# A four-layer graph network: edge rows projected in the first sort, padded item tables, node bounds found by wide matmuls

## The diff under test

The host hands over the edge features turned (`edges_t`, 14.4 MB). During the first sort TensorE multiplies them with the first 64 rows of the message weights, and ScalarE puts the products and the neighbour's id into the table `recp`, from which the `ep` round now gathers; layer 2 adds these rows and has no projection any more. The bounds of each list are searched: a matmul picks, for each of 25 tiles of nodes, the partition's row in which a node begins, and VectorE counts the entries below it. The item tables of layer 1 have 16 columns for 14 items, and the small tile `place` lies in PSUM.

```diff
+EB = 40
+NEB = J // EB
+UNITS = J // 8
+STAGES = 2
+LOADS = ((0, 1), (1, 3), (3, 6), (6, NEB))
...
@@ sort_keys: tensor (scalar has edges.keep in the same places)
                 if first:
+                    for i in range(AHEAD):
+                        edges.project(nc, pe, i)
                     pe.wait_ge(consts, 1)
                 for m, (c, t, at) in enumerate(swaps):
                     pe.wait_ge(step, at)
                     for g in range(4):
                         last = nc.tensor.transpose(turn_ps[m % 2][:, g * P:(g + 1) * P], c[:, g * P:(g + 1) * P], K.ident[:, :])
                     last.then_inc(turned, 1)
+                    if first:
+                        for i in units_after(m):
+                            edges.project(nc, pe, i)
...
+    def load(self, K, sp):
+        sp.dma_start(self.others[:, :], K.a["others"].rearrange("(p j) -> p j", p=P)).then_inc(self.listed, 16)
...
+        cols = EB // 2 * P
+        for (b0, b1), landed in zip(LOADS, self.fetched):
+            sp.dma_start(self.at[:, b0:b1, :].rearrange("p b c -> p (b c)"), K.a["edges_t"][:, b0 * cols:b1 * cols]).then_inc(landed, 16)
+
+    def project(self, nc, pe, i):
+        b, r = i // 5, i % 5
...
+        if i >= 4:
+            pe.wait_ge(self.kept, i - 3)
+        for k in range(4):
+            c = r * 4 + k
+            last = nc.tensor.matmul(self.banks[i % 4][:, k * P:(k + 1) * P], self.at[:, b, c * P:(c + 1) * P], self.W[:, :],
+                                    start=True, stop=True)
+        last.then_inc(self.projected, 1)
+
+    def keep(self, nc, act, i, table):
+        b, r = i // 5, i % 5
+        s = b % STAGES
...
+        if r == 0:
+            if b >= STAGES:
+                act.wait_ge(self.stored[s], b // STAGES * 16)
+            nc.scalar.copy(self.stage[:, s, :, D], self.others[:, b * EB:(b + 1) * EB])
+        act.wait_ge(self.projected, i + 1)
+        nc.scalar.copy(self.stage[:, s, r * 8:(r + 1) * 8, 0:D].bitcast(F32),
+                       self.banks[i % 4][:, :].rearrange("p (j d) -> p j d", d=D)).then_inc(self.kept, 1)
+        if r == 4:
+            act.wait_ge(self.kept, i + 1)
+            act.dma_start(table.rearrange("(p j) d -> p j d", p=P)[:, b * EB:(b + 1) * EB, :],
+                          self.stage[:, s]).then_inc(self.stored[s], 16)
+
+AHEAD = 20
+
+def units_after(m):
+    return range(AHEAD + (UNITS - AHEAD) * m // 14, AHEAD + (UNITS - AHEAD) * (m + 1) // 14)
...
@@ list_setup, vector
-                with dve.Fori(0, NBLK // 2) as it:
-                    for s in range(2):
-                        dve.wait_ge(used, it * 2 + s + 1)
-                        js = bass.ds((it * 2 + s) * TB, TB)
-                        v.tensor_tensor(one_hi[:, s], hi[:, js].unsqueeze(2).to_broadcast([P, TB, HI]),
-                                        K.iot[:, 0:HI].unsqueeze(1).to_broadcast([P, TB, HI]), ALU.is_equal)
-                        v.tensor_tensor(one_lo[:, s], lo[:, js].unsqueeze(2).to_broadcast([P, TB, LO]),
-                                        K.iot[:, 0:LO].unsqueeze(1).to_broadcast([P, TB, LO]), ALU.is_equal).then_inc(hot, 1)
...
+                for w, n in groups:
+                    ws = slice(w * P, (w + n) * P)
+                    v.tensor_scalar(past[:, ws], K.iot[:, ws], f[:, 1:2], None, ALU.is_gt)
+                    v.drain()
+                    v.scalar_tensor_tensor(held[:, ws], K.iot[:, ws], f[:, 0:1], past[:, ws], ALU.is_gt, ALU.subtract).then_inc(hot, 1)
+                for t, (w, n) in enumerate(groups):
+                    dve.wait_ge(fetched, t + 1)
+                    v.tensor_tensor(inside[:, t % 2, 0:n], rows[t % 2][:, 0:n, 0:J],
+                                    limit[:, w:w + n].unsqueeze(2).to_broadcast([P, n, J]), ALU.is_gt)
+                    v.tensor_copy(start[:, w:w + n], rows[t % 2][:, 0:n, J])
+                    v.drain().then_inc(counted, 1)
+                    v.tensor_reduce(count[:, w:w + n], inside[:, t % 2, 0:n], AX.X, ALU.add)
...
@@ list_setup, tensor: the 440 histogram matmuls are gone
+                for t, (w, n) in enumerate(groups):
+                    pe.wait_ge(hot, t + 1)
+                    if t >= 2:
+                        pe.wait_ge(counted, t - 1)
+                    for i in range(n):
+                        last = nc.tensor.matmul(rows[t % 2][:, i, 0:J + 1], held[:, (w + i) * P:(w + i + 1) * P], turned[:, :],
+                                                start=True, stop=True)
+                    last.then_inc(fetched, 1)
...
@@ edge_gathers
-                        out=ring.rows[:, s, j, :], out_offset=None, in_=K.a["rec_d"],
+                        out=ring.rows[:, s, j, :], out_offset=None, in_=K.recp,
@@ layer1_sums
-        place = ph.sb("place", [P, 2, IB, WIN])
+        place = ph.ps("place", (P, 512))[:, 0:2 * IB * WIN].rearrange("p (b i w) -> p b i w", b=2, i=IB)
+        ranks = ph.ps("ranks", (P, 512))[:, 0:WIN]
...
-                        slots = values(nc, K.item_slot[0:1, bass.ds(n * IB, IB)], mybir.EngineType.PE, IB - 1)
+                        slots = values(nc, K.item_slot[0:1, bass.ds(n, 1), 0:IB].rearrange("p b i -> p (b i)"), mybir.EngineType.PE, IB - 1)
...
@@ layer2_gather: the whole tensor program and the copies of scalar are gone
-                    v.tensor_tensor(by_entry(mix[:, :, 1:]), by_entry(mix[:, :, 1:]), proj[:, s, c0:c0 + n], ALU.add)
+                    dve.wait_ge(fetched[s], (b // RING + 1) * 16)
+                    v.tensor_tensor(by_entry(mix[:, :, 1:]), by_entry(mix[:, :, 1:]),
+                                    u[:, s, c0:c0 + n, 0:D].bitcast(F32), ALU.add)
```

More of the change, by code:

```diff
@@ L44 @@
 ITEMS = IB * BODIES
+IBW = 16
 R0 = 36
@@ L110, in build @@
         K.co_parts = sb("co_parts", [P, 8])
-        K.item_out = sb("item_out", [1, ITEMS], I32)
+        K.item_out = sb("item_out", [1, BODIES, IBW], I32)
         K.body_w = sb("body_w", [1, BODIES], I32)
-        K.item_slot = sb("item_slot", [1, ITEMS], I32)
+        K.item_slot = sb("item_slot", [1, BODIES, IBW], I32)
         K.item_first = sb("item_first", [1, BODIES], I32)
@@ L118, in build @@
         K.iot = sb("iot", [P, NP])
-        K.lower = sb("lower", [NP // 64, NP // 64])
         K.sums0 = dram("sums0", (L, D))
@@ L123, in build @@
         K.rowsd = dram("rowsd", (P, J, RE), I32)
+        K.recp = dram("recp", (L, RE), I32)
         K.pairs = dram("pairs", (SORT_L,), I32)
@@ L129, in build @@
         K.g1 = dram("g1", (P, J, D + 1))
-        sort_keys(K, "s", K.a["nodess"], K.by_src.key, first=True)
-        layer0_pass(K)
-        layer0_finish(K)
+        with Phase(K, "front") as K.front:
+            K.front.stage = K.front.sb("stage", [P, STAGES, EB, RE], I32)
+            sort_keys(K, "s", K.a["nodess"], K.by_src.key, first=True)
+            layer0_pass(K)
+            layer0_finish(K)
         with Phase(K, "ep") as ph:
@@ L242, in sort_keys @@
         turn_ps = [ph.ps(f"turn{i}") for i in range(2)]
-        loaded, consts, cleared, step, turned, swapped, done_, stored, blank, zeroed = ph.sems(
-            "loaded", "consts", "cleared", "step", "turned", "swapped", "done", "stored", "blank", "zeroed")
+        loaded, step, turned, swapped, done_, stored = ph.sems("loaded", "step", "turned", "swapped", "done", "stored")
+        if first:
+            consts, cleared, blank, zeroed = ph.sems("consts", "cleared", "blank", "zeroed")
         swaps = []
+        if first:
+            edges = K.edges = EdgeTable(K, ph, K.front)
         with Step(nc, pool_ahead=not first) as block:
@@ L251, in _ @@
                     nc.gpsimd.iota(K.cid[:, :], [[1, W]], base=KEY_ONE, channel_multiplier=W)
+                    edges.clear(nc, pool)
                     nc.gpsimd.memset(K.x[:, NT - 1, :], 0.0).then_inc(cleared, 1)
@@ L259, in _ @@
                     nc.gpsimd.iota(K.iot[:, :], [[1, NP]], base=0, channel_multiplier=0, allow_small_or_imprecise_dtypes=True)
[L260 to L264, removed]
             @block.vector
@@ L339, in _ @@
                     last.then_inc(turned, 1)
+                    if first:
+                        for i in units_after(m):
+                            edges.project(nc, pe, i)
             @block.scalar
             def _(act):
+                if first:
+                    for i in range(AHEAD):
+                        edges.keep(nc, act, i, K.recp)
                 for m, (c, t, at) in enumerate(() if alone else swaps):
@@ L353, in _ @@
                 if first:
+                    edges.load(K, sp)
                     sp.dma_start(K.x[:, 0:NT - 1, :], K.a["x"][0:(NT - 1) * P, :].rearrange("(w p) d -> p w d", p=P)).then_inc(stored, 16)
@@ L368, in _, with __init__, clear, wait_stored @@
                     sp.wait_ge(zeroed, 64)
+class EdgeTable:
+    def __init__(self, K, ph, outer):
+        self.at = ph.sb("at", [P, NEB, EB // 2 * P])
+        self.W = ph.sb("W", [P, 2 * D])
+        self.others = ph.sb("others", [P, J], I32)
```

(182 more changed lines are left out.)

11 lines of the change are left out of this document (removed).

## The program it belongs to

```python
edge_index = jnp.stack([src, dst])
h = jnp.maximum(_layernorm(x), 0.0)
x = x + _L0_gnn_ref(h, edge_index, edge_attr_32, ...)   # segment sum, max, mean of edge_attr_32 by src, then a dense net
h = jnp.maximum(_layernorm(x), 0.0)
x = x + _L1_gnn_ref(h, edge_index, ...)                 # attention with 8 heads, softmax over the edges of a dst
h = jnp.maximum(_layernorm(x), 0.0)
x = x + _L2_gnn_ref(h, edge_attr_64, ..., src, dst)     # messages:
#   msg_in = concatenate([edge_emb, sender_emb, receiver_emb]); h = silu(msg_in @ W1_msg + b1_msg)
#   edge_messages = h @ W2_msg + b2_msg, segment mean by dst, then an update of the node
h = jnp.maximum(_layernorm(x), 0.0)
x = x + _L3_gnn_ref(h, edge_index, edge_weight, ...)    # similarity-weighted sums by src
```

## The kernel as it stood

| what | before |
|---|---|
| median of 3 runs | 3682.18 us (3675.3 to 3687.49) |
| the profiled execution | 3677.1 us, span 3675.4 us |
| busy: PE / DVE / ACT / POOL | 1102.1 / 1378.1 / 577.8 / 2320.8 us |
| gathers `l0g`, `l1g`, `ep`, `l2g`, `l3g`, mean of one | 1095, 961, 1101, 944, 944 ns |
| granted TensorE clock | 1.00 from 0 to 600 us, 0.50 from about 920 us on |
| bytes moved by DMA | 225.39 MB; mean 61 GB/s, fastest of 40 slices 116 GB/s |
| a store of 1452 KB to `rowsd`, issue to landing | 5.9 us |

### Its profile

The page is one execution under the profiler, slowest core; times in us unless marked ns, Lnnn a source line. Parts: engine busy times, 40 slices in busy tenths (PEclk is TensorE's granted clock), DMA queues, the critical chain, the costliest instruction groups (busy, mean ns, idle before and its releaser), DMA issues. The chain is left out here.

```text
span 3675.4 us, 19087 instructions
## 1 busy us (share of the span) xinstructions
PE 1102.1 (30%) x5260; PEld 896.6 (24%) x5261; DVE 1378.1 (37%) x1998; ACT 577.8 (16%) x589; POOL 2320.8 (63%) x2341
## 2 busy tenths in 40 slices
PE   0111200014000000247777785364565450000001
PEld 0111200013000000126666674253454330000001
DVE  7777741113850000363333312043243332435343
ACT  0000041111000000110000011244444331112110
POOL 0287877750777777377777770577777417777772
PEclk9999999997555555565555555555555555555555
DMA  3011132211456757313333221323323122232231
GB/s 39 8 21 14 16 80 46 46 46 18 50 56 61 64 54 62 29 24 105 92 90 105 67 41 53 68 84 116 115 84 115 59 33 69 69 84 76 76 84 35
DMA packets 203941, 225.39 MB, mean 61 GB/s; under 512 B 153023, under 2 KB 160544, under 8 KB 197609
## 3 DMA queue, kind: packets, MB, share of 16 engines
q0 software_dynamic: 74336, 117.21, 16.4%
q1 hardware_dynamic: 73066, 92.88, 8.9%
q10 hardware_dynamic: 56480, 14.64, 6.3%
HBM read 142.49 MB, written 82.10 MB: 61 GB/s over the span
## 5 line engine op out<-in xcount | busy, mean ns | idle before, releaser
L626 POOL DMA_INDIRECT l0g_rows<-in_rec_s,ents x440 | 481.6, 1095 | 284.1 <-DVEq L447 150.3
L1044 POOL DMA_INDIRECT ep_rows<-in_rec_d,ep_ring_idx x440 | 484.4, 1101 | 178.7 <-issue 131.0
L576 POOL DMA_INDIRECT l1g_rows<-tab,l1g_ring_idx x440 | 423.0, 961 | 139.4 <-issue 131.0
L576 POOL DMA_INDIRECT l2g_rows<-tab,l2g_ring_idx x440 | 415.5, 944 | 139.2 <-issue 131.0
L576 POOL DMA_INDIRECT l3g_rows<-tab,l3g_ring_idx x440 | 415.4, 944 | 139.2 <-issue 131.0
L1474 PE MATMUL l1a_pa<-l1a_g,l1a_wt 128*128 x1288 | 286.8, 419 | 0.0
L1474 PEld LDWEIGHTS l1a_pa<-l1a_g,l1a_wt 128*128 128x128 f32 x1288 | 278.2, 331 | 34.1 <-issue 34.1
L759 PE MATMUL colsums_nmp<-ident,colsums_nmb 128*64 128x128 f32 x4 | 1.4, 448 | 941.4 <-DVEq L777 941.4
L759 PEld LDWEIGHTS colsums_nmp<-ident,colsums_nmb 128*64 128x64 f32 x4 | 0.6, 204 | 941.9 <-DVEq L777 941.9
L1854 PE MATMUL l2g_pu<-l2g_wm,l2g_at 64*128 64x64 f32 x880 | 216.1, 424 | 5.5 <-ACT l2g_proj L1873 5.5
L1854 PEld LDWEIGHTS l2g_pu<-l2g_wm,l2g_at 64*128 64x128 f32 x880 | 195.8, 325 | 45.2 <-issue 45.2
(11 more groups left out here) (529 smaller groups left out, 2804.9 us busy)
## 6 DMA issues: line engine op xcount, KB each, us to landing
l1a_g<-g SPq DMA_DIRECT2D x46, 455.0 KB, 3.5
rowsd<-ep_rows POOLq DMA_DIRECT2D x10, 1452.0 KB, 5.9
l2g_u<-rowsd SPq DMA_DIRECT2D x10, 1452.0 KB, 10.0
g<-l1g_rows ACTq DMA_DIRECT2D x10, 1430.0 KB, 26.0
sums<-l0s_sums SPq DMA_DIRECT2D x10, 1408.0 KB, 4.9
sums<-l3g_sums SPq DMA_DIRECT2D x10, 1408.0 KB, 5.1
sums<-l2o_sums SPq DMA_DIRECT2D x9, 1408.0 KB, 6.0
l0g_rows<-in_rec_s,ents POOLq DMA_INDIRECT x440, 2.4
```

The source lines that it names most:

```text
L576: nc.gpsimd.indirect_dma_start(out=ring.rows[:, s, j, :], out_offset=None, in_=table, in_offset=bass.IndirectOffsetOnAxis(ap=ring.idx[:, s ...
L626: nc.gpsimd.indirect_dma_start(out=rows[:, j, :], out_offset=None, in_=K.a["rec_s"], in_offset=bass.IndirectOffsetOnAxis(ap=K.by_src.ent[: ...
L1044: nc.gpsimd.indirect_dma_start(out=ring.rows[:, s, j, :], out_offset=None, in_=K.a["rec_d"], in_offset=bass.IndirectOffsetOnAxis(ap=ring.i ...
```

## Timing with the edit

Run time went down by 4.4%.

The changed kernel takes 3519.39 us (median of 8 runs, 3517.31 to 3525.38) against 3681.46 us of the kernel before on the same chip: a ratio of 0.9561, 95% interval 0.9551 to 0.9572, or 162 us less. The forecast was 3633 us and at best 3590 us. The profiled execution has a span of 3514.9 us (3675.4 us before).

A forecast was written before the change was run, and what follows sets the result against it. Five rounds of 440 row gathers on GpSimd were taken to set most of the span. The terms summed as 3682 - 43 + 6 - 12 = 3633 us, range 3590 to 3662.

The forecast's parts named there:

- an unknown part: Layer 1's sums: padding the item tables removes an unknown part of 80 us of TensorE idle time, taken as 12 us.
- not 43: Layer 0's gathers beside both list set-ups: 26 and 24 us too much, less 7 us given back, net about -43 us.
- The windows taken for the loss: Layer 0's gathers beside the one-hots: 37 in 72 us cost 26 us too much, 39 in 73 us cost 24 us.
- the 7 us that the forecast gave back: List set-ups: nine short operations with two SBUF inputs remain per list, some 0.4 us each, 7 us back.
- Faster edge gathers bring nothing: Layer 1: GpSimd waits 83 us for the engines' meeting before layer 2's gather, so faster edge gathers bring nothing.
- The projection in layer 2 was hidden behind gathers: 0: Layer 2: the projection of the edges was hidden behind gathers, so removing it there changes the time by 0.
- not 6: First sort: matrix units of the edge projection stand between swaps on both queues, so a few swaps come late, +6 us.
- The forecast's strongest way to a slower kernel: First sort: edge traffic does not fit at 116 GB/s, takes 250 us, kernel about 3730 us; slower given 0.06.

## Looking back

### Why the prediction missed

**The main cause of the 162 us is the register loads of layer 1's sums, about 87 us, and the forecast priced them at 12 us.** It saw that TensorE idled about 3.5 us at issue in each turn of two bodies, 80 us in all, named the loads from the item tables, and then took "an unknown part", 12 us, as the padding's gain. That term is what failed. The padding removes practically all of it: 81.7 us of idle time before, 3.4 us after, and the stretch of the sums falls from 426 to 339 us. With the changed kernel's tables put back to 14 columns, 78.8 us of idle time came back and the kernel took 3599.25 us.

**What the padding does is put each row on a 16-byte boundary.** In rows of 14 integers (56 bytes) every odd row begins 8 bytes past one, and the idle time stood ahead of the odd bodies (a body handles 14 items, with one row of each table; a turn of the loop runs two), the first of them ahead of the loop. With rows of 16 integers moved by 8 bytes every body waited, 189 us in all, and the kernel took 3700.14 us. With rows of 20 integers (80 bytes) 1.0 us was left, at 3513.81 us. The profile before showed the pattern: body 1 waited 3.18 us and body 2 did not wait. Whoever counts which bodies wait, and at which address each begins to read, sees that one property of the table is behind all of it, and prices the term at all or nothing.

**Searching the node bounds in place of the one-hot histograms took 57 us off layer 0's gathers, not 43.** The mechanism was right: while VectorE writes one-hots from two operands in SBUF, a GpSimd gather takes 2.06 to 2.70 us and not 0.94. Two sizes were off. The windows taken for the loss left out the first microseconds of each stretch of one-hots: the gathers that began there, from 155 to 168 and from 390 to 402 us, took 8 us more than 0.94 us each. And the 7 us that the forecast gave back for short two-operand instructions did not come: gathers beside the search stay at 0.94 us. The kernel before with the search alone took 54 us less. On this the Trainium skill, page "SBUF — State Buffer", section "Who interferes with whom", states that a VectorE instruction with two inputs in SBUF contends with a GpSimd instruction that reads SBUF, and one with at most one such input, outside the two-port modes, does not. The trace agrees on both sides: 2.70 us beside the one-hots, 0.94 us beside a comparison of 1320 elements per partition that reads PSUM and SBUF.

**"Faster edge gathers bring nothing" was argued from the kernel before, and held no longer once the sums were shorter.** There GpSimd waited 83 us after its last edge rows (the `ep` gathers) for the end of layer 1. With the sums 87 us shorter that slack is used up: with padded tables alone, GpSimd had only 16.5 us of waiting left and the kernel gained 65 us of the stretch's 89. With `place` in PSUM the edge gathers are faster, mean 1013 ns and not 1101, and that keeps them off the path. It is the tile that does it and not the new source of the rows: with the tile alone back in SBUF the mean was 1104 ns. That kernel took 3534.55 us, 20.7 us more than one with the tile in PSUM and rows of 20 integers on the same chip (3513.81 us). By the 83 us of waiting the tile's move alone would have brought nothing before, which no run tried; beside the shorter sums it was worth 21 us.

**"The projection in layer 2 was hidden behind gathers: 0" failed at the end of the round, by 14 us.** It was hidden as long as gathers followed. In block 8, the one ahead of the last, ScalarE's copies for the last block's projection stood between the activation (silu) and the copy that packs the block's sums: 23.3 us from one to the other, against 9.1 us after. From the last gather of layer 2 to the first of layer 3 it took 144.6 us before and 130.8 us after; with the padding alone it was 143.7 us, with the search alone 145.1 us, and in the changed kernel with 14 columns 130.0 us. So it goes with the projection. That the copies are the cause is read from the order on ScalarE; no run moved them alone.

**The projection in the first sort cost 1 us, not 6.** The forecast's strongest way to a slower kernel, that 29 MB more would not fit beside the sort at 116 GB/s, did not come near: the queues moved 216 GB/s in the sort. The 116 GB/s of the kernel before, its fastest slice, showed what that kernel asked for and not what the queues can do; a single store of 1452 KB in 5.9 us (252 GB/s with 1024 bytes to the KB) was the better row, and it stood on the page.

Added up from the traces, the forecast's terms beside them: +1 us for the sort (+6), -57.5 for the gathers of layer 0 (-43), -87 for the sums (-12), -14 for the end of layer 2 (0), -3 for the rest, -160.5 us in all. The 3.8 us between layer 0's gathers and layer 1's were not followed up.

### What to carry to other kernels

When idle time "at issue" stands ahead of some rounds and not of others, list which ones and what differs in their addresses before pricing it; here the table from which TensorE loads its registers wanted rows that begin on a 16-byte boundary. When a stretch on the path gets shorter, look at what ran beside it: its slack shrinks with it, and a saving there that was worth nothing becomes worth something. And ask of work that is hidden behind a steady stream what it delays at the stream's end.

### What the runs showed of the hardware that was not expected

- A load of 14 values into TensorE's registers from a row 8 bytes off a 16-byte boundary goes with 3.2 to 4.0 us of idle time in most bodies, in a few with more (up to 8.4 us); with rows on the boundary 1.0 to 3.4 us were left in all 46 bodies. The loads themselves are not among the profile's recorded instructions, so whether the load or something behind it takes the time stays open, and offsets other than 8 bytes were not tried.
- TensorE's granted clock: with 77 us of work in the first 156 us it averaged 0.80 of full speed (2.4 GHz) there, and 0.69 from 168 to 240 us, where the kernel before, with 16 us of work in the sort, kept 1.00 to 600 us. With the search alone (16 us of work in the sort) it was 1.00 in the sort and again 0.69 from 168 to 240 us: the fall behind the sort needs no projection. From about 180 us on the page of the changed kernel shows 0.5 to 0.6, at or near the lower level of 1.2 GHz. No stretch got longer for it: from the last gather of layer 0 to the first of layer 1 it took 144.4 us after and 148.2 us before.
